# Four score strips and their bases issued in a row in the attention blocks of a decoder kernel

## What was changed

The four bases of a block are issued together near the end of the block before it, ahead of the last weighted product, strip 1 last, behind a wait for the queries. The four score products follow each other directly behind that last weighted product. The bases and scores that stood between the steps that finish the other sequence are gone from there. VectorE, ScalarE and GpSimd programs are as before.

```diff
-    def score_base(b, t, r):
+    def score_bases(b, t):
         if t == SELF:
             pe.wait_ge(s.kT_ready, b + 1)
             ...
-            pe.matmul(m.banks[b][:, r, :], m.ident_bf[:, :], m.mask[:, :, :], start=True, ...)
-        else:
-            pe.matmul(m.banks[b][:, r, :], m.fill[:, 0:P], m.fill[:, :], start=True, ...)
+        for r in (0, 2, 3, 1):
+            if r == 1:
+                pe.wait_ge(s.qT_ready[b], t + 1)
+            if t == SELF:
+                pe.matmul(m.banks[b][:, r, :], m.ident_bf[:, :], m.mask[:, :, :], start=True, ...)
+            else:
+                pe.matmul(m.banks[b][:, r, :], m.fill[:, 0:P], m.fill[:, :], start=True, ...)
-    def scores(b, t, r):
+    def scores(b, t):
         ...
+        for r in range(STRIPS):
+            rows = slice(STRIP * r, STRIP * r + STRIP)
+            pe.matmul(m.banks[b][:, r, :], m.qT[b][rows, :], m.kT_heads[t][b][rows, :, :], ...)
     def attention(b, t):
         if before >= SELF:
             weighted_back(other, before)
-        score_base(b, t, 1)
-        scores(b, t, 1)
-        if before >= SELF:
             heads_back(other, before)
-        score_base(b, t, 2)
-        score_base(b, t, 3)
-        if before >= SELF:
             attention_residual(other, before)
             attention_out(other, before)
-        scores(b, t, 2)
-        scores(b, t, 3)
         probs(b, t, 0)
         ...
         weighted(b, t, 2)
         if before < CROSS:
-            score_base(other, before + 1, 0)
+            score_bases(other, before + 1)
         weighted(b, t, 3)
         if before < CROSS:
-            scores(other, before + 1, 0)
+            scores(other, before + 1)
     ...
-    score_base(0, SELF, 0)
-    scores(0, SELF, 0)
+    score_bases(0, SELF)
+    scores(0, SELF)
```

More of the change, by code:

```diff
@@ L902, in score_base @@
             pe.wait_ge(s.ident_bf_set, 2)
-            pe.matmul(m.banks[b][:, r, :], m.ident_bf[:, :], m.mask[:, :, :], start=True, stop=False, skip_group_check=True)
-        else:
-            pe.matmul(m.banks[b][:, r, :], m.fill[:, 0:P], m.fill[:, :], start=True, stop=False, skip_group_check=True)
-    def scores(b, t, r):
+        for r in (0, 2, 3, 1):
+            if r == 1:
+                pe.wait_ge(s.qT_ready[b], t + 1)
+            if t == SELF:
+                pe.matmul(m.banks[b][:, r, :], m.ident_bf[:, :], m.mask[:, :, :], start=True, stop=False, skip_group_check=True)
+            else:
+                pe.matmul(m.banks[b][:, r, :], m.fill[:, 0:P], m.fill[:, :], start=True, stop=False, skip_group_check=True)
+    def scores(b, t):
         pe.wait_ge(s.qT_ready[b], t + 1)
@@ L911, in scores @@
             pe.wait_ge(s.kT_cross_ready, HS * B)
-        rows = slice(STRIP * r, STRIP * r + STRIP)
-        pe.matmul(m.banks[b][:, r, :], m.qT[b][rows, :], m.kT_heads[t][b][rows, :, :], start=False, stop=True,
-                  skip_group_check=True).then_inc(s.S_done[b], 1)
+        for r in range(STRIPS):
+            rows = slice(STRIP * r, STRIP * r + STRIP)
+            pe.matmul(m.banks[b][:, r, :], m.qT[b][rows, :], m.kT_heads[t][b][rows, :, :], start=False, stop=True,
+                      skip_group_check=True).then_inc(s.S_done[b], 1)
     def probs(b, t, r):
```

## The program it belongs to

```python
# x: (16, 128, 128); six linear-attention layers, then self attention, cross attention, two feed-forward parts
x = _layernorm(x + _L0_attn_ref(x, ...))          # the stack: DEPTH = 6
def _mha(q_in, kv_in, ..., causal):               # H = 16 heads of 8
    scores = jnp.einsum('bhqd,bhkd->bhqk', q, k) / np.sqrt(DH)
    if causal:
        scores = jnp.where(tril, scores, -jnp.inf)
    attn = jax.nn.softmax(scores, axis=-1)
    out = jnp.einsum('bhqk,bhkd->bhqd', attn, v)
    return out.reshape(b, s, d) @ wo + bo
x = _layer_norm(_mha(x, x, ..., True) + x)        # SELF
y = _layer_norm(_mha(x, encoder_output, ..., False) + x)   # CROSS
h = relu(y @ f_w1 + f_b1) @ f_w2 + f_b2           # then a norm, and a second feed-forward part with a norm
```

## Where the time went without the edit

| what | value |
|---|---|
| time, median of 3 runs | 119.81 us (118.84 to 120.15) |
| profiled execution: span of its slowest core (core 2) | 118.6 us (cores: 112.1 to 118.6) |
| PE busy | 93.6 us, 79% |
| VectorE (DVE) busy | 63.5 us, 54% |
| ScalarE (ACT) busy | 63.6 us, 54% |
| score products (L913) on the chain that ended last | 12% of the span |
| mean granted TensorE clock, cores 0 to 7 | 0.982 0.990 0.922 0.987 0.967 0.988 0.983 0.930 |

### Profiler output for the unedited kernel

How to read it: one execution, slowest core, us unless ns; L and a number is a source line. 1 busy time by engine, 2 the same in 40 slices (tenths; PEclk the granted TensorE clock), 3 DMA queues, 4 the chain that set the end, 5 groups by cost and what they waited for, 6 DMA issues and landing times.

```text
span 118.6 us, 1949 instructions; the slowest of 8 cores (112.1 to 118.6 us)
## 1 busy us (share of the span) xinstructions
PE 93.6 (79%) x602; PEld 62.8 (53%) x610; DVE 63.5 (54%) x223; ACT 63.6 (54%) x232; POOL 36.4 (31%) x94
## 2 busy tenths in 40 slices
PE   6651988888888888779999998997998966499810
PEld 2130856666666756642396346445544745497600
DVE  0341176676666666553294479258357707415661
ACT  4024578996776667713474458486645570324400
POOL 7363544332235545452000013004002202623531
PEclk9985599999999999999559999999999999959997
DMA  2999887200000000000000000000000000000001
GB/s 56 234 200 318 253 239 214 74 21 0 0 0 0 0 0 6 0 0 0 0 3 0 0 6 0 0 3 0 6 0 0 0 0 0 0 6 0 0 0 44
DMA packets 5210, 4.99 MB, mean 42 GB/s; under 512 B 336, under 2 KB 4688, under 8 KB 5200
## 3 DMA queue, kind: packets, MB, share of 16 engines
q1 hardware_dynamic: 4912, 4.65, 14.3%
q10 hardware_dynamic: 288, 0.21, 0.7%
HBM read 4.73 MB, written 0.13 MB: 41 GB/s over the span
## 4 chain that ended last, share of the span: by engine, by line
PE 56%; ACT 13%; DVE 13%; DMA 7%; issue 5%; POOL 2%; SPq 1%; POOLq 1%
PE psum L775 14%; PE psum L913 12%; DMA b_out<-in_b_out 7%; PE psum L772 7%; PE psum L919 6%; ACT ek L613 5%; DVE hT L425 4%; PE psum L976 3%; ACT prob L705 3%; DVE nkmax L430 3%; PE psum L814 3%; PE psum L780 2%; PE psum L932 2%; ACT probT L732 2%; PE psum L941 2%
## 5 line engine op out<-in xcount | busy, mean ns | idle before, releaser
L705 ACT ACTIVATE prob<-psum,negmax 128x128 f32<-128x128 f32 x64 | 17.9, 376 | 14.0 <-DVE negmax L494 14.0
L343 POOL TENSOR_TENSOR rstd<-veps,minus_half 128x1 f32<-128x1 f32 x12 | 6.7, 558 | 46.1 <-DVE veps L486 46.1
L494 DVE TENSOR_REDUCE negmax<-psum 128x4 f32<-128x512 f32 x16 | 10.9, 690 | 14.8 <-PE psum L913 14.8
L913 PE MATMUL psum<-kT_heads,qT 32*128 32x512 f32 x32 | 14.4, 702 | 0.0
L267 POOL TENSOR_TENSOR rstd<-var,minus_half 128x1 f32<-128x1 f32 x12 | 6.6, 551 | 23.8 <-DVE var L405 23.8
L919 PE MATMUL psum<-ident,prob 128*128 128x128 f32 x64 | 11.5, 311 | 0.3
L919 PEld LDWEIGHTS psum<-ident,prob 128*128 128x128 f32 x64 | 7.9, 156 | 5.8 <-ACT prob L705 5.4
L780 PE MATMUL psum<-fill 128*128 128x512 bf16 x27 | 9.7, 462 | 1.2 <-DVE fill L384 1.2
L772 PE MATMUL psum<-ident,ek 128*128 128x128 f32 x12 | 4.1, 340 | 5.8 <-ACT ek L613 5.8
L775 PE MATMUL psum<-w_qkv,hT 128*128 128x128 f32 x24 | 6.2, 341 | 3.0 <-DVE hT L425 3.0
L425 DVE TENSOR_SCALAR hT<-psum,col 128x128 f32<-128x128 f32 x12 | 4.9, 410 | 6.0 <-PE psum L772 6.0
(11 more groups left out here) (128 smaller groups left out, 212.0 us busy)
## 6 DMA issues: line engine op xcount, KB each, us to landing
w<-in_w SPq DMA_DIRECT2D x2, 512.0 KB, 13.5
w_qkv<-in_w_qkv SPq DMA_DIRECT2D x1, 960.0 KB, 12.2
row<-in_rows SPq DMA_DIRECT2D x1, 896.0 KB, 16.6
w_att<-in_w_att SPq DMA_DIRECT2D x1, 512.0 KB, 16.2
w_out<-in_w_out SPq DMA_DIRECT2D x1, 384.0 KB, 6.3
b_out<-in_b_out SPq DMA_DIRECT2D x1, 384.0 KB, 8.5
w_qkv<-in_w_qkv ACTq DMA_DIRECT2D x1, 192.0 KB, 3.1
xin<-in_x SPq DMA_DIRECT2D x1, 128.0 KB, 3.4
```

The source lines that it names most:

```text
L494: dve.tensor_reduce(m.negmax[b][:, HS * r:HS * r + HS], m.banks[b][:, r, :].rearrange("p (j n) -> p j n", j=HS), AX.X, ALU.max, negate=Tru ...
L705: last = act.activation(m.prob[b][:, h, :], m.banks[b][:, r, P * j:P * j + P], ACT.Exp, bias=m.negmax[b][:, h:h + 1])
L913: pe.matmul(m.banks[b][:, r, :], m.qT[b][rows, :], m.kT_heads[t][b][rows, :, :], start=False, stop=True, skip_group_check=True).then_inc(s ...
```

## On the chip

The edit cost 5.5% of the run time.

The changed kernel took 125.78 us (median of 4 runs, 124.59 to 126.16) against 119.47 us (4 runs of the kernel before, 118.84 to 120.15): ratio 1.0546, 95% interval 1.0471 to 1.0621. The kernel is 5.5% slower, above the range of the prediction. The profiled execution took 125.8 us, its slowest core spans 124.0 us.

What follows compares the result with a forecast made beforehand. TensorE, busy about nine tenths of each middle block but chained with VectorE and ScalarE, was taken as the limit. About 1 us saved in three middle blocks and 0.6 us in the first gave 118.2 us, range 116.2 to 120.6.

Steps and rivals of the forecast that it cites:

- Four strips cost 1.1 to 1.6 us in place of 3.3 us: Scores in a middle block: four strips run side by side, 1.1 to 1.6 us against 3.3, freeing TensorE 1.7 to 2.2 us.
- The normalisation and the last exponentials come 0.5 to 0.75 us earlier: Middle block, behind the scores: normalisation and last exponentials, which waited for late maxima, come 0.5 to 0.75 us earlier.
- Three more bases in front of the last weighted product give about 0.4 us back: Between third and fourth weighted products: three more bases, 0.2 to 0.3 us each, 0.25 us hidden, lose about 0.4 us.
- Net gain of 0.2 to 0.4 us in each middle block: Three middle blocks: earlier exponentials less the added bases gain 0.2 to 0.4 us each, about 1 us in all.
- About 0.6 us saved in the first block: First block, slowest core's clock at 0.50: fewer score stretches there save about 0.6 us more.
- The sum left the clock at what it was: Whole kernel: about 1 us from middle blocks and 0.6 us from the first, with no new clock loss counted.
- counter-case: Attention blocks: TensorE, less busy between strips, is granted the half clock, costing about 3 us, near 121.4 us; slower 0.16.

## Afterwards

### Why the prediction was wrong

The main cause of the 5.5% is TensorE's granted clock. With the four strips side by side, TensorE is left with waits between the scores and the other sequence's normalisation (busy for 1.59 of 4.00 us); on some cores its clock falls to half there in block after block, and the slowest core sets the time. Putting matmuls that compute nothing into these waits held the clock at 1.00 on all eight cores through the four blocks and brought the changed kernel from 125.78 us (ratio 1.0546 to the kernel before) to 118.82 us (ratio 0.9855).

- *Four strips cost 1.1 to 1.6 us in place of 3.3 us.* Right: 1.14 us for all four, 1.12 us for one; the three old stretches make 3.37 us. The Trainium skill, page "TensorEngine Tiling (Array Packing)", section "Key Properties", says that different tiles of the array can load weights and multiply in parallel; the trace agrees, with these numbers.
- *The normalisation and the last exponentials come 0.5 to 0.75 us earlier.* Right in kind and nearly in size: the last exponentials start 0.8 us earlier behind the scores (5.11 against 5.92 us).
- *Three more bases in front of the last weighted product give about 0.4 us back.* Right: with the bases in a row and the scores in their old places a middle block took 10.54 us at the full clock, against 10.11 us before.
- *Net gain of 0.2 to 0.4 us in each middle block.* Over-sized: its own terms, 0.5 to 0.75 less 0.4, give 0.1 to 0.35 us, and at the full clock a block took 10.00 to 10.06 us, against 10.11 to 10.12 us. On such a core the transpose of the normalised rows came 0.65 us earlier behind the scores (5.61 against 6.26 us), and the part behind it took 0.54 us longer (4.39 against 3.85 us).
- *About 0.6 us saved in the first block.* Wrong, and not by the clock alone. The four scores now end together, and TensorE then waits 1.94 us for maxima and exponentials. Where the clock held, the block took 10.19 to 10.20 us, against 9.80 us before: the new order itself costs 0.4 us there. And in the changed kernel all eight cores lost clock in this block (two before), so that it took 11.07 to 11.75 us. On the core that was slowest before the change and had lost the clock there already, it went from 12.01 to 11.74 us. Fills in all blocks gave 118.82 us and fills in the later blocks alone 119.77 us, so holding the clock in the first block is worth about 1 us, with intervals that overlap.
- *The sum left the clock at what it was.* This is the step that failed. The 1.7 to 2.2 us of TensorE's time that the change frees in a block were booked as a small gain or nothing; they were a loss. The half clock was named as a counter-case, but priced at about 3 us (121.4 us; 118.2 and 3 make 121.2) and left out of the sum, with a chance of 0.16 for slower; the kernel came out 6.3 us above the kernel before. On the slowest core the clock fell in every later block: the second and third took 12.55 and 11.36 us, where a core at the full clock took 10.06 and 10.00 us, and the last was hit too. With fills in the first block alone the kernel still took 124.45 us (ratio 1.0299), with fills in the later blocks alone 119.77 us (0.9931): most of the loss lies in the later blocks.

The three waits behind the scores, 0.68, 0.29 and 1.44 us, are each short, and on two of the eight cores the clock fell behind them in every later block. The Trainium skill, page "TensorE: Matmul & The Clock Gate", section "A second HAM failure mode: psum-queue depth-cycling", describes another kernel's TensorE, which idles briefly but often between groups of matmuls and so swings between its two clocks. This trace agrees: 1.00, then 0.50, then 1.00 again within one block of 12.55 us.

Not settled: why, of eight cores with the same program and waits, two lost the clock in every later block and the others in none; in each of the four executions two cores span over 120 us, and which ones they are changes. Nor are waits the whole account of when the clock falls. With the bases alone in a row, six cores lost it in a later block (0.66 to 0.83), though no wait there was longer than 0.51 us. In the kernel before, the slowest core lost it in the first block (0.50) after TensorE had been busy for 2.87 of 3.00 us, with bases and score products on 32 rows. The fills both close the waits and add products on all 128 rows; no run parts the two, so what in them holds the clock stays open.

### What to carry to other kernels

Time freed on a TensorE that waits for other engines is not free: look at what it will do in the new gaps, and at the granted clock of every core, since the slowest one is the time. Before merging work that kept it busy, price the half clock for each repeated stretch, and see whether a few fills in the waits hold it: here they cost nothing and were worth some 7 us. Work that only adds zeros is best left out, or kept away from a product that others wait for: in front of one, eight such matmuls cost 1.65 us.

### What the hardware showed that was not expected

- Four products on 32 rows each, 512 columns in f32, took 1.14 us together and 1.12 us alone: the fourfold overlap is nearly complete.
- The loss of the clock differs from core to core in one execution: spans of 113.6 to 124.0 us, mean clocks of 0.972 to 0.864, for the same program.
- Removing work made a kernel with clock losses faster by more than that work is worth: leaving out the zero bases gave 4.8 points of ratio, and 1.5 where the clock was held.
